# Graph transformer block on one core: the first edge scans moved ahead of the last expert batches

**Profiler page.** How to read it: one execution, slowest core, us unless ns; L and a number is a source line. 1 busy time by engine, 2 the same in 40 slices (tenths; PEclk the granted TensorE clock), 3 DMA queues, 4 the chain that set the end, 5 groups by cost and what they waited for, 6 DMA issues and landing times.

```text
span 622.5 us, 7636 instructions
## 1 busy us (share of the span) xinstructions
PE 428.1 (69%) x2157; PEld 269.4 (43%) x2157; DVE 427.6 (69%) x1050; ACT 268.3 (43%) x600; POOL 321.8 (52%) x313
## 2 busy tenths in 40 slices
PE   2999999903878879688787878689897975030000
PEld 1556557702424435344344423558676864030000
DVE  8999993194645655666589894486878788960294
ACT  1977771015365775877836356522222210020122
POOL 2677777478777777730000000017777777837312
PEclk9999996555557896998957667655555555555555
DMA  7100000000000000010000000021000111031002
GB/s 259 53 1 1 0 0 3 13 1 1 1 2 1 3 3 1 3 34 0 1 1 0 2 0 2 1 18 9 8 9 8 9 8 9 6 117 33 7 0 50
DMA packets 20528, 10.53 MB, mean 17 GB/s; under 512 B 15875, under 2 KB 19295, under 8 KB 20241
## 3 DMA queue, kind: packets, MB, share of 16 engines
q1 hardware_dynamic: 10449, 8.11, 4.6%
q0 software_dynamic: 9712, 1.91, 3.7%
q10 hardware_dynamic: 336, 0.18, 0.1%
HBM read 6.15 MB, written 3.93 MB: 16 GB/s over the span
## 4 chain that ended last, share of the span: by engine, by line
PE 35%; DVE 24%; POOL 15%; issue 13%; ACT 8%; DMA 3%; POOLq 1%; SPq 0%; ACTq 0%; DVEq 0%
POOL last_edges L566 11%; PE ps L760 7%; PE ps L871 5%; PE ps L876 4%; POOL ends L624 4%; PE ps L865 3%; PE ps L740 3%; DVE negmax L1424 3%; PE ps L816 2%; PE ps L822 2%; DVE hot_lo L1521 2%; DVE adst_e L1512 2%; DVE big L1510 2%; PE ps L731 2%; PE ps L728 1%
## 5 line engine op out<-in xcount | busy, mean ns | idle before, releaser
L617 POOL DMA_INDIRECT state<-node_rows,src_idx x96 | 98.5, 1026 | 173.4 <-DMA node_rows<-tab 144.4
L606 POOL DMA_INDIRECT exchange<-lane_list,slot_i x104 | 105.4, 1013 | 32.2 <-issue 31.2
L1424 DVE TENSOR_REDUCE negmax<-ps 125x1 f32<-125x375 f32 x192 | 93.0, 541 | 33.8 <-PE ps L822 26.4
L566 POOL DMA_INDIRECT last_edges<-member x72 | 75.6, 1050 | 37.4 <-issue 21.6
L876 PEld LDWEIGHTS ps<-w2s,tok_x 128*125 128x125 f32 x192 | 47.4, 332 | 39.9 <-ACT tok_x L1054 22.7
L822 PE MATMUL ps<-big 64*125 64x375 bf16 x168 | 53.8, 418 | 13.7 <-DVE negmax L1424 13.5
L816 PE MATMUL ps<-big 64*125 64x375 bf16 x192 | 60.1, 407 | 2.5 <-DMA big<-maxT 0.8
L926 ACT ACTIVATE state<-ps 64x375 f32<-64x375 f32 x112 | 53.5, 477 | 15.0 <-PE ps L682 13.5
L876 PE MATMUL ps<-w2s,tok_x 128*125 128x64 f32 x192 | 43.7, 401 | 23.2 <-ACT tok_x L1054 22.5
L871 PE MATMUL ps<-add_in,w1s 65*128 (+1 forms) x64 | 49.2, 882 | 0.0
L760 PE MATMUL ps<-state,big 125*32 125x375 f32 x144 | 45.9, 610 | 4.3 <-ACT big L970 3.4
(11 more groups left out here) (301 smaller groups left out, 900.0 us busy)
## 6 DMA issues: line engine op xcount, KB each, us to landing
exchange<-lane_list,slot_i POOLq DMA_INDIRECT x104
state<-node_rows,src_idx POOLq DMA_INDIRECT x96, 2.4
last_edges<-member POOLq DMA_INDIRECT x72, 2.1
big<-in_gat_dst SPq DMA_DIRECT2D x1, 1024.0 KB, 7.2
big<-in_gat_src SPq DMA_DIRECT2D x1, 1024.0 KB, 9.6
big<-maxT SPq DMA_DIRECT2D x64, 1.5 KB
upper_rows<-big SPq DMA_DIRECT2D x1, 843.8 KB
edge_rows<-big SPq DMA_DIRECT2D x1, 843.8 KB
```

Source lines behind the costliest of these rows:

```text
L566: pool.indirect_dma_start(out=last_edges, out_offset=bass.IndirectOffsetOnAxis(ap=tgt_slot_i[:, c:c + 1], axis=0), in_=tgt_val[:, c:c + 1] ...
L606: pool.indirect_dma_start(out=exchange, out_offset=bass.IndirectOffsetOnAxis(ap=slot_i[:, c:c + 1], axis=0), in_=lane_list[:, c:c + 1], in ...
L617: pool.indirect_dma_start(out=got[:, c, :], out_offset=None, in_=node_rows, in_offset=bass.IndirectOffsetOnAxis(ap=src_idx[:, c:c + 1], ax ...
L1424: v.tensor_reduce(negmax[0:P, t:t + 1, head], ps[0:P, bank + t, 0:L], AX, ALU.max, negate=True).then_inc(max_done, 1)
```

**Starting point.**

- time, median of 3 runs: 621.71 us (618.04 to 621.81)
- the profiled execution's own time: 624.28 us
- its span: 622.5 us
- TensorE matmul busy: 428.1 us (69%)
- VectorE (DVE) busy: 427.6 us (69%)
- ScalarE (ACT) busy: 268.3 us (43%)
- GpSimd (POOL) busy: 321.8 us (52%)
- granted TensorE clock, 400 us to the end: 0.50 of full speed
- gathers of node rows (L617): 96, mean 1026 ns

**Computes.**

```python
def _L0_ffn_ref(x, ...):                    # x: layernorm(h), 8 x 375 x 64
    h = (x_flat @ W_gat).reshape(M, HEADS, NUM_EXPERTS)
    a_src = (h * att_src).sum(-1)
    a_dst = (h * att_dst).sum(-1)
    e = leaky_relu(a_src[src] + a_dst[dst], negative_slope=0.2)
    e_max = segment_max(e, dst, num_segments=M)
    ee = exp(e - e_max[dst])
    denom = segment_sum(ee, dst, num_segments=M)
    alpha = ee / (denom[dst] + 1e-16)
    agg = segment_sum(h[src] * alpha[:, :, None], dst, num_segments=M)... + b_gat
    scores = layernorm(agg).reshape(M, HEADS, NUM_EXPERTS).mean(1)
    topk_s, topk_i = top_k(scores, 2)
    w = softmax(topk_s)
    for ei in range(NUM_EXPERTS):
        g = where(topk_i == ei, w, 0.0).sum(-1)
        hh = gelu(x @ W1[ei] + b1[ei])
        out = out + g[..., None] * (hh @ W2[ei] + b2[ei])
```

**Change tried.** The scans over the first 72 columns come behind five batches of experts. The sixth batch stands between the two scan calls, the seventh behind the second, then the sink and the fold of the histogram and the differences over seven batches. The four `target_score` calls stand behind batches two to five. ScalarE's order of Gelu and exponentials follows.

```diff
--- before.py
+++ after.py
@@ -425,6 +425,7 @@
 
         SOON = B - 2
         EARLY = 7
+        AHEAD, BETWEEN = 5, 6
         N_CONSTS = 5
         N_WEIGHTS = 10
         HALF_U = ((0, 2), (64, 0))
@@ -1053,7 +1054,7 @@
                     act.wait_ge(y_full, b * EX + e + 1)
                     act.activation(hid[:, e, :], ps[:, e, 0:L], ACT.Gelu).then_inc(hid_ready, 1)
 
-            with act.Fori(0, EARLY) as b:
+            with act.Fori(0, AHEAD) as b:
                 hidden(b)
 
             def exponentials(n, out_, in_):
@@ -1061,8 +1062,9 @@
                 act.activation(out_, in_, ACT.Exp).then_inc(exp_out, 1)
 
             exponentials(1, expo[0:P, :, 0:SPLIT, :], expo[0:P, :, 0:SPLIT, :])
+            hidden(AHEAD)
             exponentials(2, expo[0:P, :, SPLIT:CAP, :], expo[0:P, :, SPLIT:CAP, :])
-            with act.Fori(EARLY, B) as b:
+            with act.Fori(BETWEEN, B) as b:
                 hidden(b)
 
             def group_exponentials(i):
@@ -1537,15 +1539,16 @@
             early = HOTS - 1 - EARLY * EX
             for i in range(early + 1):
                 hot_group(i)
-            for b in range(EARLY):
+
+            def counted_outputs(b):
                 for e in range(EX):
                     expert_output(b, e)
                     hot_group(early + 1 + b * EX + e)
-                if b % 2:
-                    target_score(b // 2)
-            target_score(GH - 1)
-            v.wait_ge(hist_done, HOTS)
-            v.tensor_copy(clampT[0:2 * HI, :], ps[0:2 * HI, 7, 0:2 * LO]).then_inc(counts_sunk, 1)
+
+            for b in range(AHEAD):
+                counted_outputs(b)
+                if b:
+                    target_score(b - 1)
 
             def differences(first, end):
 
@@ -1554,10 +1557,6 @@
                 for e in range(1, EX):
                     did(v.tensor_tensor(yexp[0:P, t, e, :], yexp[0:P, t, e, :], yexp[0:P, t, 0, :], ALU.subtract))
                 did(v.tensor_tensor(h[0:P, t, :], h[0:P, t, :], yexp[0:P, t, 0, :], ALU.add))
-
-            differences(0, EARLY)
-            v.wait_ge(counts_folded, 1)
-            v.tensor_copy(counts[:, :], ps[0:HI, 7, 256:256 + LO]).then_inc(counts_ready, 1)
 
             v.wait_ge(lastrow_in, 16)
             r4 = [P, NT, GH]
@@ -1625,10 +1624,17 @@
             v.wait_ge(gathered, 16 * SPLIT)
             edge_sums(0, SPLIT, lambda: ask_exp(1))
             v.sem_inc(res_ready, 1)
+            counted_outputs(AHEAD)
             v.wait_ge(gathered_late, 16 * (LONG - SPLIT))
             v.wait_ge(long_gathered, 1)
             edge_sums(SPLIT, CAP, lambda: ask_exp(2))
             v.sem_inc(res_ready, 1)
+            counted_outputs(BETWEEN)
+            v.wait_ge(hist_done, HOTS)
+            v.tensor_copy(clampT[0:2 * HI, :], ps[0:2 * HI, 7, 0:2 * LO]).then_inc(counts_sunk, 1)
+            v.wait_ge(counts_folded, 1)
+            v.tensor_copy(counts[:, :], ps[0:HI, 7, 256:256 + LO]).then_inc(counts_ready, 1)
+            differences(0, EARLY)
             with v.Fori(EARLY, B) as b:
                 expert_outputs(b)
             differences(EARLY, B)
```

**Outcome.** Change in run time: +3.4%.

The kernel became slower: 640.0 us median (639.2 to 644.16, 4 runs) against 620.79 us for the kernel before (618.04 to 621.81, 4 runs, one more than in the table above), ratio 1.034 with a 95% interval of 1.0277 to 1.0403. The profiled execution has a span of 642.3 us, 19.8 us over that of before.

A forecast was written before the change was run, and what follows sets the result against it. The last end gather's landing was taken to start the tail: end gathers begin 14 us earlier, a 5.9 us hold-up takes part back, and the tail comes 6.8 us sooner. Forecast 615.0 us, range 609.5 to 619.0.

The forecast's parts named there:

- the stores near 527 us: Before the end gathers: the first scans take 10 us, end at 518, and their stores land near 527.
- The fold of the counts: On VectorE behind the seventh batch: the count fold finishes at 562.5 us, followed by the differences over seven batches.
- The start of the scans and of the batches: On VectorE: five batches by about 501, gather 72 landed near 508.5, second scans done at 548, seventh batch at 560.
- The rival named in the prediction as the strongest way to a slower kernel: Batches restart slowly after scans idle TensorE; VectorE's work passes 590, ending near 628 us; slower by over 1% given 0.03.
- The row gathers freed from the differences: On GpSimd: the differences no longer hold up the row gathers, so the last one starts near 538.
- The hold-up moved into the end gathers: Last twelve end gathers on GpSimd: the differences add 5.9 us, moving the last start from 569.4 to 575.3.
- VectorE doesn't bind: Before the tail: VectorE is done with experts and counts near 575, ahead of the tail's start at 579.3.
- the 6.8 us of the sum: Start of the tail: 579.3 in place of 586.07, so 6.8 us less.

**Why the prediction was wrong.**

**The measured cause.** SyncE issues its DMAs in program order, and its wait for the folded counts stands ahead of the stores of the scans. The change moved the counts from 534.5 us to 562.4 us, so the store of the first scans, finished at 517.9 us, went out at 564.58 us, 19.7 us later than before the change. The gathers of segment ends wait for that store, the serial tail waits for them, and the tail started 19.9 us later; the medians differ by 19.2 us (640.0 against 620.79). With SyncE's stores put ahead of the counts in the changed kernel, it took 615.56 us, 1.6% less than the kernel before in 13 runs beside it (624.38 us; ratio 0.9845, interval 0.9815 to 0.9874). With only the counts made late in the kernel before, it took 635.49 us against 624.38 us. With only SyncE's order changed in the kernel before, no difference could be measured (ratio 0.9974, interval 0.9937 to 1.0011).

This is what a page states, too: by the Trainium skill, "DMA: Bandwidth & Descriptors", section "Anatomy of one DMA — SWDGE (gpsimd) path", DMA engines don't wait on semaphores, and a wait happens on the issuing sequencer before the dispatch. The traces agree: SyncE's wait for the counts lasted 146.5 us after the change, against 117.9 before, and the three stores behind it went out within 0.8 us of one another once it ended.

**The step that failed: the stores near 527 us.** The prediction said that the first scans end at 518 us and their stores land near 527 us. The scans did end at 517.9 us. The store went out at 564.58 and the first end gather could start at 573.21, not at 539. The prediction took for granted that a store is issued when its data is ready. The fold of the counts was in the sum, at 562.5 us (measured 562.4), but only as work of VectorE; what else waited for it on SyncE was not followed. The store's own length was fine: from its issue to the first end gather it was 8.6 us after the change and 8.5 us before.

**The start of the scans and of the batches: right.** The first scans were to wait for gather 72 until 508.5 (measured 508.0), the second to be done at 548 (547.4), and the seventh batch at 560 (560.0, the end of its last one-hot). The work on VectorE before the tail was to end at 575 (574.7). TensorE's idle times of 20.59 and 16.55 us around the scans cost nothing: VectorE then waited 31.19 us for the end gathers. The rival named in the prediction as the strongest way to a slower kernel, late batches on VectorE, was not the one that came.

**The row gathers freed from the differences: right.** The last row gather started at 536.4, forecast near 538, and no gather among the rows took longer than 1.32 us after the change, where one had taken 6.74 us.

**The hold-up moved into the end gathers: no part of the outcome, and not 5.9 us of the tail.** The prediction added 5.9 us because one gather had taken 6.74 us for 0.94 while VectorE took the differences to expert 0 over seven batches, and it read this as operations that GpSimd can't get past. In the changed kernel the differences ran at 562.4 to 568.3 us while GpSimd stood idle. With the stores put first they met an end gather, which took 5.95 us, but VectorE's own work ended last there, at 577.32, some 0.3 us behind the gathers. So the hold-up cost that execution little or nothing, and the prediction's other statement, that VectorE doesn't bind, doesn't hold in that kernel. The reading itself is too strong as well: with only the counts made late in the kernel before, the same four operations ran beside gathers of 2.12, 1.17, 1.17 and 1.16 us. What decides between one long gather and four short ones is open. With the differences left out of the kernel with the stores first, the times stayed the same (615.3 against 615.56 us), while the traced tail came 5.7 us earlier.

The Trainium skill, "SBUF — State Buffer", section "Who interferes with whom", says that a VectorE instruction with two SBUF inputs contends with a GpSimd instruction that reads SBUF. The traces agree that it does: the differences have two SBUF inputs, the indirect gathers read their indices from SBUF, and no gather that started during them kept its 0.94 us. On the size they differ, from 1.16 to 6.74 us. The target scores, with one input in PSUM, ran 2.75 us long beside row gathers of 0.94 to 0.95 us.

**A term that the sum lacked: stores beside gathers.** With the stores put first, both 844 KB stores ran while the rows were still being gathered. The share of time in which the DMA engines were busy was 0.89 from 520 to 540 us, against 0.17 in the changed kernel, where no store ran then; from 535 to 540 us it was still 0.92. These are the windows of the kernel with the stores first and of the kernel after (busy times of the engines, then granted clock, DMA share, GB/s):

```profile
520.00:540.00 20.00, 4.69 (x27) 3.90 (x26) 4.67 (x6) 0.00 (x0) 15.12 (x17) 0.50 0.89 64
```

```profile
520.00:540.00 20.00, 8.18 (x42) 6.61 (x41) 7.51 (x11) 0.00 (x0) 13.20 (x14) 0.50 0.17 8
```

And these are the times from issue to landing of the row gathers between 514 and 542 us, stores first and after:

```profile
DMA to landing us min/median/max: 3.5/8.4/9.8
```

```profile
DMA to landing us min/median/max: 3.0/3.1/3.4
```

GpSimd issued them at the same pace in both, but with the stores first the second scans started 129.51 us after the first row gather (542.59 - 413.08) in place of 123.24 (539.83 - 416.59). This pushed the last store back, and GpSimd waited 6.22 us for it; and it pushed the rest of VectorE's work back, which ended 164.24 us after the first row gather (577.32 - 413.08) in place of 158.15 (574.74 - 416.59) and so came last. So even with the right order of SyncE the tail comes only 2.9 us earlier than before, taken from the first row gather, and not the 6.8 us of the sum. The near hit on the total, 615.56 us against a forecast of 615.0, is therefore partly luck and doesn't confirm the terms: in the profiled executions 4.2 of the 7.2 us between the spans (615.3 against 622.5) arose ahead of the gathers, where the code is the same. That the late landing comes from the two stores is read from the traces; no run took one of them away.

**What to carry to other kernels.**

When work is moved on one engine, list every semaphore that it raises later, and read the program of each engine that waits on it to the next line: in an in-order queue a wait that used to be over early holds back all that stands behind it, also stores whose data has long been ready. Queue stores in the order in which their data will be ready after the move. And when a large store is brought forward beside a stream of small gathers, count the longer landing of the gathers. When an operation is left out to see what it costs, check in the trace whether it also stood in another engine's chain.

**What the hardware showed that was not expected.**

Row gathers land late beside large stores: with two 844 KB stores under way they landed 8.4 us after issue in place of 3.1 us (medians), and the DMA share stood at 0.89 for 20 us while only 64 GB/s moved. With the same stores beside no row gathers, before the change, 109 to 131 GB/s moved at a share of 0.31 to 0.32 (545 to 555 us). The issue of the gathers on GpSimd was not slowed by it. Not every small gather suffers so: before the change the end gathers of 553 to 562 us ran beside the rest of the stores, at 123 GB/s and a share of 0.39 (555 to 560 us), and landed after 4.5 us, against 2.4 us for the last twelve. Why the row gathers fare worse is open.
